# Expert tiles that weight their rows and add them to the residual in the output, without a combine stage

**Profiler page.** One profiled execution on the slowest core, in us unless ns is written; L12 is line 12 of the kernel. 1 busy time (PEld: TensorE's weight loads), 2 busy tenths in 40 slices (PEclk: granted clock), 3 DMA queues, 4 the chain that ended last, 5 costly groups with the idle time before them and its releaser, 6 DMA issues. The chain is left out here.

```text
span 2366.8 us, 50240 instructions
## 1 busy us (share of the span) xinstructions
PE 1929.7 (82%) x17520; PEld 1373.6 (58%) x17521; DVE 1429.5 (60%) x3146; ACT 1244.6 (53%) x2319; POOL 267.6 (11%) x468
## 2 busy tenths in 40 slices
PE   3999599898898989989889899699559999999600
PEld 1555477777777777777777777355435555555300
DVE  3553477777777777777777777467552222222255
ACT  1222488888888888888888888011142222222111
POOL 0000000000000000000000000000011111111175
PEclk7999799999999999999999999799659999999955
DMA  6543311121201212111102110466652222222278
GB/s 246 165 147 119 95 49 44 29 62 26 62 28 42 60 28 55 35 44 44 44 26 62 33 37 11 148 212 212 223 176 80 80 80 82 82 84 80 84 202 255
DMA packets 129443, 217.22 MB, mean 92 GB/s; under 512 B 17404, under 2 KB 68604, under 8 KB 126472
## 3 DMA queue, kind: packets, MB, share of 16 engines
q1 hardware_dynamic: 88936, 124.49, 17.7%
q0 software_dynamic: 14976, 44.06, 6.4%
q10 hardware_dynamic: 25344, 46.15, 5.5%
HBM read 141.20 MB, written 73.42 MB: 91 GB/s over the span
## 5 line engine op out<-in xcount | busy, mean ns | idle before, releaser
L746 PE MATMUL a_t<-a_idn,a_xs 128*128 128x128 f32 x4352 | 632.8, 277 | 76.4 <-ACT a_rt L691 71.9
L669 ACT ACTIVATE a_xs<-a_xs,a_mn 128x1664 f32<-128x1664 f32 (+15 forms) x512 | 613.5, 1199 | 98.2 <-DVE a_mn L620 96.2
L620 DVE CUSTOM_DVE_ANT_0 a_xs<-a_s,a_dist 128x1024 f32<-128x1024 f32 (+7 forms) x512 | 503.7, 988 | 253.5 <-PE a_s L721 250.6
L746 PEld LDWEIGHTS a_t<-a_idn,a_xs 128*128 128x128 f32 x4352 | 497.2, 141 | 191.4 <-ACT a_rt L691 76.2
L721 PE MATMUL a_s<-a_kp,a_qp 128*128 128x512 f32 (+3 forms) x1280 | 448.8, 416 | 51.9 <-DVE a_mn L620 32.8
L685 ACT ACTIVATE a_pt<-a_t 128x512 f32<-128x512 f32 x704 | 396.1, 586 | 134.9 <-PE a_t L746 134.3
L758 PE MATMUL a_o<-a_pt,v_all 128*32 128x128 f32 x8704 | 290.7, 275 | 0.0
L630 DVE COPY a_pt<-a_t 128x512 f32<-128x512 f32 x384 | 264.1, 688 | 43.1 <-PE a_t L746 42.8
L721 PEld LDWEIGHTS a_s<-a_kp,a_qp 128*128 128x128 f32 x1280 | 205.4, 193 | 79.3 <-DVE a_mn L620 59.6
L758 PEld LDWEIGHTS a_o<-a_pt,v_all 128*32 128x32 f32 x8704 | 221.9, 109 | 48.9 <-issue 40.5
L1346 PE MATMUL e_pz<-w,e_xtt 128*128 x576 | 191.7, 476 | 35.3 <-ACT e_xtt L1394 34.7
(11 more groups left out here) (145 smaller groups left out, 1633.2 us busy)
## 6 DMA issues: line engine op xcount, KB each, us to landing
a_qp<-q_dram SPq DMA_DIRECT2D x256, 128.0 KB, 3.2
y_dram<-e_ys SPq DMA_DIRECT2D x72, 256.0 KB, 2.0
p_xt<-x SPq DMA_DIRECT2D x32, 256.0 KB, 3.1
q_dram<-p_hi ACTq DMA_DIRECT2D x32, 256.0 KB, 2.5
q_dram<-p_lo ACTq DMA_DIRECT2D x32, 256.0 KB, 2.8
a_kp<-k_dram SPq DMA_DIRECT2D x32, 256.0 KB, 5.6
o_dram<-a_os POOLq DMA_DIRECT2D x128, 64.0 KB, 1.8
g_ot<-o_dram SPq DMA_DIRECT2D x32, 256.0 KB, 4.0
```

The lines of the kernel that those rows point to most:

```text
L620: nc.vector.tensor_tensor_reduce(out=xs[:, n % XR, r, row:row + b - a], in0=sp_ps[hs % 2][:, 0:b - a], in1=dst[:, off + a:off + b], scale= ...
L669: nc.scalar.activation(xs[:, n % XR, r, a:b], xs[:, n % XR, r, a:b], ACT.Exp, scale=-1.0, bias=mn[:, n % XR, r, 1 + small:2 + small], accu ...
L746: last = nc.tensor.transpose(bank(n, b)[:, r * P:(r + 1) * P], xs[:, n % XR, r, b * P:(b + 1) * P], idn[:])
```

**Old kernel.**

| | before |
|---|---|
| median of 3 runs | 2364.25 us (2364.12 to 2368.88) |
| the profiled execution | 2368.56 us, its span 2366.8 us |
| TensorE busy (matmuls) | 1929.7 us, 82% of the span |
| VectorE busy | 1429.5 us, 60% |
| ScalarE busy | 1244.6 us, 53% |
| GpSimd busy | 267.6 us, 11% |
| DMA, mean | 92 GB/s |

**Reference program.**

```python
B, S, D, H, E, TOP_K = 2, 2048, 512, 352, 8, 2           # 4096 tokens
x = x + ga * attention(layernorm(x) * (1 + ca) + sa)     # the residual
h = layernorm(x) * (1 + cb) + sb
scores = h @ gate_w.T + gate_b + bias
top_scores, top_idx = top_k(scores, TOP_K)
gates = softmax(top_scores)
comb = sum(one_hot(top_idx, E) * gates[..., None], axis=1)
hid = silu(einsum('td,ehd->teh', h, w1) + b1)
y = einsum('teh,edh->ted', hid, w2) + b2
out = x + gb * einsum('ted,te->td', y, comb)
```

**Modification.**

`route` no longer makes `slots`. It makes a table of 16 weights for each token (batch by expert; the gate value where the token uses the expert, zero elsewhere) and stores it to `weight_dram`, and for each row of the expert tiles the row of the output that it goes to (`slot_row`); padding rows go to 128 extra rows at the end of `out`, which the host cuts off. `mix_and_gate` stores the residual to `out` instead of `x1_dram`. In `run_experts` GpSimd gathers for each tile, besides the input rows, the weight rows; VectorE multiplies the tile by weight and `gb` for each batch and adds the two parts; GpSimd scatters the tile to `out` with an indirect DMA that adds to what is there, each after the one before it has landed. The store to `y_dram`, the early load of half of the residual and the whole of `combine` are gone.

```diff
 def route(...):
...
-                for k in range(2):
-                    then(nc.vector.tensor_tensor(hit[:], mask[k][:], place[:], ALU.mult))
-                    then(nc.vector.tensor_reduce(slot_f[:], hit[:], AX.X, ALU.add))
-                    nc.vector.tensor_copy(slots[:, :, k], slot_f[:]).then_inc(slots_done, 1)
-                    dve.wait_ge(slots_done, k + 1)
...
+                then(nc.vector.memset(weights[:], 0.0))
+                then(nc.vector.tensor_tensor(weighted[:], mask[0][:], gates[:, 0, :].unsqueeze(2).broadcast_to([P, NT, E]),
+                                             ALU.mult))
+                then(nc.vector.tensor_tensor(mask[1][:], mask[1][:], gates[:, 1, :].unsqueeze(2).broadcast_to([P, NT, E]),
+                                             ALU.mult))
+                for b in range(B):
+                    t = slice(b * NB, (b + 1) * NB)
+                    nc.vector.tensor_tensor(weights[:, t, b, :], weighted[:, t, :], mask[1][:, t, :],
+                                            ALU.add).then_inc(weights_done, 1)
...
                     nc.vector.tensor_scalar(slot_token[:, bass.ds(k * TILES, TILES)], token[:, l, :],
                                             float(P // 2), float(NT * P - 1), ALU.add, ALU.min).then_inc(kept, 1)
+                    nc.vector.tensor_scalar(beyond[:, l, :], token[:, l, :], float(NT * P - P // 2), number[:, 0:1],
+                                            ALU.is_ge, ALU.mult).then_inc(beyond_done, 1)
+                    dve.wait_ge(beyond_done, k + 1)
+                    nc.vector.scalar_tensor_tensor(out=slot_row[:, bass.ds(k * TILES, TILES)], in0=token[:, l, :],
+                                                   scalar=float(P // 2), in1=beyond[:, l, :], op0=ALU.add,
+                                                   op1=ALU.add).then_inc(row_kept, 1)
...
 def run_experts(...):
...
             @block.sync
             def _(sp):
                 sp.dma_start(idn[:], ident).then_inc(idn_in, 16)
-                fetch(sp)
...
-                        sp.dma_start(y_dram[bass.ds(n * (RX * P) + l * P, P), :], ys[:, l % RY, :])\
-                          .then_inc(y_out[l % RY], 16)
...
                 def output(n, l):
                     k = n * RX + l
                     e = nc.vector.value_load(tile_expert[0:1, bass.ds(k, 1)], min_val=0, max_val=E - 1)
                     dve.wait_ge(down_done, 2 + k + 1)
-                    dve.wait_ge(y_out[l % RY], n * (RX // RY * 16) + (l // RY + 1) * 16)
-                    nc.vector.scalar_tensor_tensor(out=ys[:, l % RY, :], in0=py[l % 2][:], scalar=0.5,
+                    nc.vector.scalar_tensor_tensor(out=yb[:], in0=py[l % 2][:], scalar=0.5,
                                                    in1=b2[:, bass.ds(e * DM, DM)], op0=ALU.mult,
-                                                   op1=ALU.add).then_inc(y_done, 1)
+                                                   op1=ALU.add).then_inc(bias_done, 1)
+                    dve.wait_ge(weight_in[l], (n + 1) * 16)
+                    dve.wait_ge(bias_done, 2 + k + 1)
+                    for b in range(B):
+                        nc.vector.scalar_tensor_tensor(out=part[:, b, :], in0=yb[:],
+                                                       scalar=weight[:, l, bass.ds(e + b * E, 1)],
+                                                       in1=rows_bc[:, b, GB, :], op0=ALU.mult,
+                                                       op1=ALU.mult).then_inc(part_done, 1)
+
+                    if RY <= l or not isinstance(n, int) or n:
+                        dve.wait_ge(y_out, (k - RY + 1) * 16)
+                    dve.wait_ge(part_done, (k + 1) * B)
+                    nc.vector.tensor_tensor(ys[:, l % RY, :], part[:, 0, :], part[:, 1, :], ALU.add).then_inc(y_done, 1)
...
             @block.gpsimd
             def _(pool):
+                def gather(n, l):
+                    k = n * RX + l
+                    pool.wait_ge(tx_done, k + 1)
+                    pool.wait_ge(y_done, k + 1)
+                    apart(pool, m.passed)
+                    nc.gpsimd.tensor_copy(where[:, l:l + 1], slot_token[:, bass.ds(k, 1)]).then_inc(where_done, 1)
+                    pool.wait_ge(where_done, k + 1)
+                    apart(pool, m.passed)
+                    pool.indirect_dma_start(xt[:, l, :], None, h2_dram,
+                                            bass.IndirectOffsetOnAxis(ap=where[:, l:l + 1], axis=0),
+                                            bounds_check=NT * P - 1, oob_is_err=False).then_inc(x_in[l], 16)
+                    pool.indirect_dma_start(weight[:, l, :], None, weight_dram,
+                                            bass.IndirectOffsetOnAxis(ap=where[:, l:l + 1], axis=0),
+                                            bounds_check=NT * P - 1, oob_is_err=False).then_inc(weight_in[l], 16)
+
+                def add(n, l):
+                    k = n * RX + l
+                    if l or not isinstance(n, int) or n:
+                        pool.wait_ge(y_out, k * 16)
+                    nc.gpsimd.tensor_copy(goal[:, l:l + 1], slot_row[:, bass.ds(k, 1)]).then_inc(goal_done, 1)
+                    pool.wait_ge(y_done, RX + k + 1)
+                    pool.wait_ge(goal_done, k + 1)
+                    apart(pool, m.passed)
+                    pool.indirect_dma_start(out, bass.IndirectOffsetOnAxis(ap=goal[:, l:l + 1], axis=0),
+                                            ys[:, l % RY, :], None, bounds_check=(NT + 1) * P - 1, oob_is_err=True,
+                                            compute_op=ALU.add).then_inc(y_out, 16)
+
+                for l in range(RX):
+                    gather(0, l)
+                for l in range(RX):
+                    add(0, l)
+                    gather(1, l)
+                with pool.Fori(1, ST // RX - 1) as n:
                     for l in range(RX):
+                        add(n, l)
+                        gather(n + 1, l)
+                for l in range(RX):
+                    add(ST // RX - 1, l)
+                pool.wait_ge(y_out, ST * 16)
-
-def combine(nc, rows_bc, gates, slots, x1_first, first_in, room, x1_dram, y_dram, out):
...
```

More of the change, by code:

```diff
@@ L787, in _, with mix_and_gate @@
                     products(PAIRS - 1, k)
-def mix_and_gate(nc, x, o_dram, wo_t, gate_w_t, gate_b, gate_bias, ident, rows_bc, top_v, top_i, x1_dram, h2_dram,
+def mix_and_gate(nc, x, o_dram, wo_t, gate_w_t, gate_b, gate_bias, ident, rows_bc, top_v, top_i, out, h2_dram,
                  fetch):
@@ L990, in _ @@
                 act.sem_inc(ht_done, RT)
-                for out in x1_out + h_out:
-                    act.sem_inc(out, 16)
+                for landed in x1_out + h_out:
+                    act.sem_inc(landed, 16)
                 def transposed(n, l):
@@ L1001, in transposed @@
                     act.wait_ge(x1_done, RP + k + 1)
-                    act.dma_start(x1_dram[bass.ds(k * P, P), :], xt[:, l % RX, :]).then_inc(x1_out[l % RX], 16)
+                    act.dma_start(out[bass.ds(k * P, P), :], xt[:, l % RX, :]).then_inc(x1_out[l % RX], 16)
                     act.wait_ge(h_done, k + 1)
@@ L1020, in _, with route @@
                     act.wait_ge(h_out[k], 16 + NT // RH * 16)
-def route(nc, top_v, top_i, before, experts, tile_start, slot_number, row_step, positions, ident, gates, slots,
-          tile_expert, slot_token, fetch):
+def route(nc, top_v, top_i, before, experts, tile_start, slot_number, row_step, positions, ident, tile_expert,
+          slot_token, slot_row, weight_dram, fetch):
     TILES = 3
@@ L1046, in route @@
         place = m.sb("r_place", [P, NT, E])
-        hit = m.sb("r_hit", [P, NT, E])
+        gates = m.sb("r_gates", [P, 2, NT])
+        weighted = m.sb("r_weighted", [P, NT, E])
+        weights = m.sb("r_weights", [P, NT, B, E])
+        beyond = m.sb("r_beyond", [P, RL, TILES])
         padded = m.sb("r_padded", [P, E])
@@ L1051, in route @@
         begins = m.sb("r_begins", [P, E])
-        slot_f = m.sb("r_slot_f", [P, NT])
         expert_f = m.sb("r_expert_f", [P, ST])
@@ L1085, in route @@
         ratio_done = m.sem("ratio_done")
-        slots_done = m.sem("slots_done")
+        weights_done = m.sem("weights_done")
+        weights_out = m.sem("weights_out")
+        beyond_done = m.sem("beyond_done")
+        row_kept = m.sem("r_row_kept")
         steps_ready = m.sem("steps_ready")
@@ L1107, in _ @@
                 fetch(sp)
+                sp.wait_ge(weights_done, B)
+                sp.dma_start(weight_dram.rearrange("(t p) n -> p t n", p=P),
+                             weights[:].rearrange("p t b e -> p t (b e)")).then_inc(weights_out, 16)
+                sp.wait_ge(weights_out, 16)
             @block.tensor
@@ L1266, in _, with run_experts @@
                 dve.wait_ge(kept, LOTS)
-def run_experts(nc, ident, w1, w2, b1, b2, weights_in, tile_expert, slot_token, h2_dram, y_dram, fetch):
```

(89 more changed lines are left out.)

**Estimate beforehand.** TensorE was taken to bound the expert stage at 6.4 us a tile, with DMA, GpSimd and VectorE alone in combine. 2364 - 134 + 2 + 6 + 6 = 2244 us, plus 4 for late scatters: 2248 us, range 2236 to 2315.

**Effect.** Change in run time: -4.0%.

| | before | after |
|---|---|---|
| median | 2366.31 us (2364.12 to 2368.88, 4 runs) | 2272.28 us (2271.61 to 2275.04, 4 runs) |
| the profiled execution | 2368.56 us, span 2366.8 us | 2272.73 us, span 2270.9 us |
| TensorE busy | 1929.7 us | 1934.4 us |
| VectorE busy | 1429.5 us | 1519.5 us |
| GpSimd busy | 267.6 us | 416.3 us |

The ratio of after to before is 0.9604, 95% interval 0.9589 to 0.9618: 4.0% or 94 us less. That lies inside the predicted range, 24 us above the predicted 2248 us.

The account below looks back on a forecast made before the run.

Parts of the forecast that it names:

- the combine stage: After TensorE's last work, near 2232.6 us: 134 us on DMA, GpSimd and VectorE alone, all on the path, goes.
- the pace of the expert tiles: Expert stage: TensorE should keep 6.4 us a tile; 4 us more allowed for tiles in which the scatter is late.
- TensorE sets the pace of the tiles: Expert stage: added VectorE work fits; GpSimd's gathers, scatter, copies and gaps, about 5.2 us, just fit into 6.4 us.
- The serial scatters as the danger: Expert tiles: scatter landing over 7 us makes rounds 8.5 us, adding 151 us: about 2395 us; chance of slower 0.12.
- The end: After the last tile's product: its three VectorE operations add 2 us and its scatter 6 us to the path.
- Routing: Routing's 24 lots each get two more operations of 0.17 us: up to 8 us on the path, 6 taken.

**Why the prediction came out right, and where 24 us were missed.**

The main cause: the combine stage had been 134.2 us at the end of the kernel with no TensorE work in it (2232.6 to 2366.8 us), all of it on the path, and the change removes it. The prediction said so, and that term held. What came back on the path was mis-sized in two of its terms, the pace of the expert tiles (the work from the first transposes to the last product) and the end. The two traces give the sum: 134.2 us gone, 5.5 us back in routing, 11.7 us in the pace of the expert tiles and 21.1 us at the end behind the last product, so -134.2 + 5.5 + 11.7 + 21.1 = -95.9 us; the spans differ by 2270.9 - 2366.8 = -95.9 us. The prediction's sum had +6, +4 and +8 us for the three, so they make 20 of the 24 us; the rest is a median of 2366.3 us before where it started from 2364, and medians that differ by 94.0 us where the two spans differ by 95.9. The range held partly by luck: it reached further up for the sake of scatters that land late, which was not what came.

- **TensorE sets the pace of the tiles: held for half of the tiles, then failed.** The prediction reckoned GpSimd's stream of DMA issues and of the index copies ahead of them (a tile's row numbers, copied for the DMA) at 5.2 us a tile and so saw room under TensorE's 6.4 us. Measured, the stream is 6.4 us: the adding scatter takes 1.62 us to issue and not the 1.0 us of a gather, the gathers 1.05 to 1.25 us, and gaps of 0.3 us were not counted. In this stream without room came two pauses of GpSimd, 1.0 and 1.3 us, whose cause is open. From the second on, half-way through the tiles, a round (from one scatter to the next) took 6.8 us on average, because GpSimd's index copy ended only with VectorE's two multiplications of the tile (mostly 0.7 us after the scatter in place of 0.2). The expert tiles took 482.4 us where they had taken 470.7; 4 us had been allowed. That the length of this stream is the cause: without the index copies the kernel took 2258.93 us, with the weights gathered in the same DMA as the inputs 2257.89 us, without the addition 2259.75 us, and with a needless extra gather 2362.0 us, 1.28 us more for each tile. Without the index copies VectorE and the DMA engines were as busy as in the changed kernel, so their load alone is not the cause. That VectorE lengthens the round: with one of its two multiplications and the final sum left out, the round stayed at 6.3 to 6.6 us behind the same two pauses and the kernel took 2261.41 us. That the pauses set it off is read from the order in the traces; no run takes them away alone. Without the index copies the same pauses came, and with the room that this left GpSimd made them up in rounds of 5.8 to 6.0 us. In the trace of the change the copy ends 0.03 us behind VectorE's multiplication in every full round from the second pause on. The Trainium skill (SBUF — State Buffer, section "SBUF: two separate sides") says that VectorE with two SBUF inputs and a GpSimd operation that reads SBUF exclude each other for the whole instruction. The trace agrees in this place.
- **The serial scatters as the danger: not the limit.** The prediction feared the chain of landings (estimated 5 us each, measured 4.7) and called it the way to a slower kernel. With odd tiles scattered to a second tensor, so that a scatter did not wait for the one before, the expert tiles took 482.8 us, no less. The danger lay next to it, in the time that GpSimd needs to issue the DMAs. GpSimd waited for landings at the end alone, three times, 9.8 us in all.
- **The end: 8 us forecast, 21.1 us measured.** The forecast was 2 us for VectorE's operations and 6 us for the last scatter. Behind the last product come VectorE's operations for the last tile (3.3 us), 4.1 us until its scatter starts (3.1 until the scatter before has landed, 1.0 for an index copy and a gap), 4.8 us for the last scatter, and then 7.2 us of DRAIN, the instruction that ends GpSimd's part of the stage, and 1.6 us of closing barriers. Such a DRAIN was there before as well, but it ended while other engines still worked; the prediction had no term for it, nor for the wait. This is read from the trace; that a shorter DRAIN would shorten the time is not shown. With SyncE waiting for the last landing in place of GpSimd, the profiled execution ended 11.1 us after the start of the last scatter in place of 13.7, but the measured time was 2272.33 us where the change took 2272.28.
- **Routing: forecast 6 us, measured 5.5 us, for a partly different reason.** The loop over the 24 lots (three tiles each) grew by 8.6 us, about what its two added operations (0.22 and 0.16 us, 24 times) take; the first transposes came only 5.5 us later, so part of the growth was made up elsewhere, and where is open. With these operations and the clamping that was there before taken out of the loop, the kernel took 2260.04 us, 12.2 us less than the change.

The Trainium skill (DMA: Bandwidth & Descriptors, section "SWDGE vs HWDGE vs iDMA") states that an accumulating DMA is issued by GpSimd only; so by it the scatter could not move to a queue of another engine. No run here shows that.

With one gather a tile, no index copies and the routing operations taken out of the loop, and SyncE waiting at the end, the kernel took 2243.24 and 2245.17 us in two sets of runs, 5.2% under before; its expert tiles took 472.0 and 471.8 us, close to the 470.7 us before the change.

**What to carry to other kernels.**

When a stage at the end leaves TensorE idle, its whole length is there to be won; then add up the in-order stream of every engine that takes over its work, each issue, copy and gap at its measured length, and not only busy time (GpSimd was 67% busy and full). An engine filled to the pace of the limiting one is a limit itself as soon as anything shifts it: the same pauses cost nothing where the stream had room. And look at what the last engine still has to do after its last transfer: waits and a DRAIN that were hidden can come to lie at the end.

**What the runs showed of the hardware that was not expected.**

- An indirect scatter that adds takes GpSimd 1.62 us to issue, a plain one 1.07 us, a gather 1.05 us, for 128 rows of 2 KB; the addition also takes the DMA engines from 0.25 to 0.45 busy at the same GB/s.
- GpSimd paused for about 1.0 and 1.3 us before its 90th and its 114th indirect DMA, at the same places in the changed kernel, with two targets, without copies, with SyncE waiting, with wide routing and with one multiplication. With one gather a tile the pauses were 0.9 us before the 80th and 1.3 us before the 114th, with a needless extra gather there was one of 1.2 us, and without the addition one of 2.5 us, both before the 114th. Without copies and with one gather together there was none above 0.6 us. The cause is open.
- GpSimd's DRAIN at the end of a stage with indirect DMAs, begun after the last had landed, took 4.5 us with 144 of them, 7.2 us with 216 (9.3 us where the scatters did not add) and 5.6 us with 288. Begun earlier, with SyncE waiting, it took 6.4 us with 144 and 9.7 us with 216, and in the kernel before, where it also began ahead of the last landing, 7.1 and 7.7 us with 72 and 64. What sets its length is open.
